# Gathers further ahead, a longer ring of outputs and an earlier first tile in an attention and mixture-of-experts kernel

## What was changed

- RING goes from 16 to 32 and YRING from 4 to 8. The 16 new places for gathered rows lie in SBUF that the attention uses until its end: 11 in the queries' buffer of batch 7 (free after the last score, so gather 16 waits for `s_ps` = 96), 5 in half of `pt` (free after the last weighing of values, so gather 27 waits for `pv_ps` = 24). The eight outputs lie in the other part of `pt`.
- After send j, gathers are issued up to 32 + 2(j+1)/3 instead of 16 + 6(j+1)/7. The number of sends (79) and of gathers (79) stays.
- The transposed rows go through bank 0 (free since the last row maximum of the attention) and DVE copies them (L1390 of the new file) instead of ACT. The transposes of tile 0 come inside batch 7, and gate-up of tile 0 right after the last weighing of values. Context and output projections of batch 7 all use banks 6 and 7 and are spread over the first tiles.
- ACT stages the weights of tiles 0 and 1 before the last copy of the attention, one of the two staging buffers now being in the former routing buffers (`choice`, one tensor for what were eight). A one-element silu ahead of the tiles makes ACT load its silu table there. The last two loads of expert weights have a semaphore of their own (`last_experts_in`), waited for ahead of tile 1.
- The expert numbers are worked out on DVE in batch 6 instead of at the start of batch 7.
- PE, ACT and DVE run all 79 tiles written out, without the loop. On PE the reading of an expert's number moves from ahead of gate-up to behind the transposes.

```diff
-    RING = 16
-    YRING = 4
+    RING = 32
+    YRING = 8
...
-        wst = late[:, 0:2 * KC * 2 * F].rearrange("p (b c f) -> p b c f", b=2, c=KC)
+        stage = [choice[:, 0:2 * KC * F], late[:, 0:2 * KC * F]]
+        wst = [home.rearrange("p (c f) -> p c f", c=KC) for home in stage]
...
+                if j == 16:
+                    pool.wait_ge(s_ps, NB * B)
+                if j == 27:
+                    pool.wait_ge(pv_ps, 3 * B)
...
-                while have < min(MT, RING + (j + 1) * 6 // 7):
+                while have < min(MT, RING + (j + 1) * 2 // 3):
...
+            weigh_v(B - 1, 2)
+            tile_gate_up(0)
+            tile_xT(1)
+            context(B - 1, 1)
             transpose_context(B - 1, 0)
-            project_out(B - 1, 0)
-            pe.wait_ge(experts_in, 16 * N_EXP)
-            pe.wait_ge(tile_e_ready, 1)
+            pe.wait_ge(experts_in, 16 * (N_EXP - 2))
+            pe.wait_ge(last_experts_in, 32)
+            for j in range(1, MT):
+                tile_gate_up(j)
+                if j + 1 < MT:
+                    tile_xT(j + 1)
+                if j == 1:
+                    project_out(B - 1, 0)
+                if j == 2:
+                    transpose_context(B - 1, 1)
+                if j == 3:
+                    project_out(B - 1, 1)
+                tile_down(j - 1)
+            tile_down(MT - 1)
...
+            act.wait_ge(tile_e_ready, 1)
+            act.wait_ge(experts_in, 16 * (N_EXP - 2))
...
+            first = [expert(0), expert(1)]
+            for j in range(2):
+                stage_weights(j, first[j])
+            keep_context(B - 1, 1)
+            act.activation(std0[:, 0:1], var_e[:, 0:1], ACT.Silu)
+            keep_cxt(B - 1, 0)
+            for j in range(MT):
+                tile_silu(j)
+                if j == 0:
+                    act.wait_ge(last_experts_in, 32)
+                if j == 2:
+                    keep_cxt(B - 1, 1)
+                if j + 2 < MT:
+                    stage_weights(j + 2, expert(j + 2))
...
+            tile_xT(0)
+            for j in range(MT):
+                if j + 1 < MT:
+                    tile_xT(j + 1)
+                if j == 0:
+                    normalise_context(B - 1, 1)
+                tile_h(j)
+                if j == 1:
+                    add_out(B - 1, 0)
+                if j == 3:
+                    add_out(B - 1, 1)
+                if j:
+                    tile_y(j - 1)
+            tile_y(MT - 1)
```

More of the change, by code:

```diff
@@ L836, in expert @@
[L836 to L855, removed]
-                                   wdn[:, bass.ds(e * FC + c, 1), :], start=(c == 0), stop=(c == FC - 1))
-                mm.then_inc(dn_ps, 1)
-            def tiles(base, turn, first, n=RING):
-                for u in range(n):
-                    j = base + u
-                    if not (first and u == 0):
-                        e = expert(j - 1)
-                    tile_gate_up(j, u % 2)
-                    if not (n == REST and u == n - 1):
-                        tile_xT(j + 1, (u + 1) % RING, turn * 16 + (32 if u == RING - 1 else 16))
-                    if not (first and u == 0):
-                        tile_down(j - 1, (u + 1) % 2, e)
-                    if first:
-                        last_output(u)
@@ L1013, in load_experts @@
                 dst = wdn[:, rows, :] if which == 2 else wgu[:, rows, which * F:(which + 1) * F]
-                act.dma_start(dst, src).then_inc(experts_in, 16)
+                landed = last_experts_in if b == B - 1 and which < 2 else experts_in
+                act.dma_start(dst, src).then_inc(landed, 16)
             def write_rows(t):
@@ L1050, in batch, with expert, stage_weights, tile_silu @@
                         keep_context(b, 0)
+            def expert(j):
+                return act.value_load(tile_e[0:1, j:j + 1], min_val=0, max_val=E - 1)
+            def stage_weights(j, e):
+                act.activation(stage[j % 2], wgu[:, bass.ds(e * KC, KC), :].rearrange("p c f -> p (c f)"), ACT.Copy
+                               ).then_inc(w_staged, 1)
+            def tile_silu(j):
+                act.wait_ge(gu_ps, j + 1)
+                act.activation(hh[:, j % 2, :], bank[:, 2 + j % 2, 0:F], ACT.Silu).then_inc(silu_ready, 1)
@@ L1368, in batch @@
                         route(b, s)
+                    if b == 6 and s == 7:
+                        tile_ends()
+                    if b == 6 and s == 8:
+                        tile_experts()
                     if b == 5 and s == 9:
@@ L1413, in tiles @@
-            def tiles(base, turn, first, n=RING):
-                for u in range(n):
-                    tile_h(base + u, u % 2)
-                    if first:
-                        if u == 0:
-                            normalise_context(B - 1, 1)
-                        if u == 2:
-                            add_out(B - 1, 1)
-                    if not (first and u == 0):
-                        sent = (u - 1) // YRING * 16
-                        tile_y(base + u - 1, (u - 1) % RING,
-                               None if first and u - 1 < YRING else turn * (RING // YRING * 16) + sent)
```

192 lines of the change are left out of this document (85 added, 107 removed).

## What the kernel has to compute

```python
x = L0_attn_x                                  # (8, 256, 256): 2048 rows
xn = _layernorm(x, axis=-1)
x = x + attn(xn) + ffn(xn)

# attn: 16 query heads of 16, one shared key and value head, causal softmax, output projection
# ffn, with 16 experts, 4 chosen per row:
logits = jnp.einsum('td,ed->te', xt, w_router)
probs = jax.nn.softmax(logits, axis=-1)
top_w, top_e = jax.lax.top_k(probs, TOP_K)
top_w = top_w / jnp.sum(jnp.abs(top_w), axis=-1, keepdims=True)
for e in range(N_EXPERTS):
    coeff = jnp.sum(jnp.where(top_e == e, top_w, 0.0), axis=-1)
    h = jax.nn.silu(xt @ w_gate[e]) * (xt @ w_up[e])
    out = out + coeff[:, None] * (h @ w_down[e])
```

## Where the time went without the edit

| | |
|---|---|
| time, median of 3 runs | 451.53 us (451.21 to 452.33) |
| the profiled execution's own time | 451.44 us |
| its span in the trace | 449.4 us |
| PE busy | 394.5 us, 88% |
| POOL busy | 300.6 us, 67% |
| ACT busy | 240.1 us, 53% |
| DVE busy | 203.7 us, 45% |

### One profiled run, no edit

One profiled execution on the slowest core, in us unless ns is written; L12 is line 12 of the kernel. 1 busy time (PEld: TensorE's weight loads), 2 busy tenths in 40 slices (PEclk: granted clock), 3 DMA queues, 4 the chain that ended last, 5 costly groups with the idle time before them and its releaser, 6 DMA issues.

```text
span 449.4 us, 8252 instructions
## 1 busy us (share of the span) xinstructions
PE 394.5 (88%) x2477; PEld 299.4 (67%) x2478; DVE 203.7 (45%) x514; ACT 240.1 (53%) x440; POOL 300.6 (67%) x323
## 2 busy tenths in 40 slices
PE   3997789889999998999999999999999998898900
PEld 1343335455455544899999999889898978787800
DVE  5777788898997751233323222222222222222200
ACT  4775034567675775666555565655655654445300
POOL 7999101049994482068888888888888888888730
PEclk9999557999999999999999999999999998989975
DMA  7399997799787799144555444555445554554136
GB/s 226 126 221 245 205 239 148 165 175 222 148 190 173 236 262 330 38 75 81 76 80 80 84 69 75 84 76 78 74 75 75 87 71 86 82 73 64 27 59 128
DMA packets 54190, 57.33 MB, mean 128 GB/s; under 512 B 11456, under 2 KB 49008, under 8 KB 53904
## 3 DMA queue, kind: packets, MB, share of 16 engines
q0 software_dynamic: 15440, 21.51, 29.0%
q1 hardware_dynamic: 25760, 22.83, 22.7%
q10 hardware_dynamic: 12960, 12.62, 10.6%
HBM read 37.40 MB, written 23.33 MB: 135 GB/s over the span
## 4 chain that ended last, share of the span: by engine, by line
PE 31%; POOL 18%; issue 18%; DMA 13%; DVE 12%; ACT 2%; SPq 1%; POOLq 0%; ACTq 0%; DVEq 0%
PE bank L845 8%; POOL ks L573 6%; DVE pmax L1190 5%; PE bank L720 5%; PE bank L651 4%; POOL odd_d L587 4%; POOL out_dram L587 4%; DMA odd_d<-late,slots 4%; PE bank L855 4%; PE bank L709 3%; DMA out_dram<-late,slots 3%; POOL late L573 2%; PE bank L748 2%; DMA qs_late<-q_d 2%; DMA qs_wgu<-nm 2%
## 5 line engine op out<-in xcount | busy, mean ns | idle before, releaser
L845 PEld LDWEIGHTS bank<-late 128*128 128x128 f32 x1264 | 152.9, 194 | 14.3 <-ACT late L1069 8.1
L845 PE MATMUL bank<-late 128*128 128x128 f32 x1264 | 158.0, 279 | 3.0 <-ACT late L1069 1.7
L1060 ACT ACTIVATE late<-wgu 128x1024 f32 x79 | 83.5, 1057 | 25.6 <-issue 25.6
L587 POOL DMA_INDIRECT out_dram<-late,slots x40 | 63.1, 1578 | 33.5 <-DVE late L1410 20.5
L983 ACT ACTIVATE pt<-bank 128x512 f32<-128x512 f32 x96 | 56.1, 599 | 52.1 <-PE bank L709 50.9
L855 PE MATMUL bank<-wdn,late 128*128 x316 | 82.8, 385 | 0.6 <-DVE late L1402 0.6
L1190 DVE TRANSPOSE_TENSOR_REDUCE pmax<-bank 128x16 f32<-128x512 f32 x96 | 66.1, 704 | 14.6 <-PE bank L651 13.8
L1065 ACT ACTIVATE late<-bank 128x256 f32<-128x256 f32 x79 | 30.3, 384 | 77.7 <-PE bank L845 77.6
L587 POOL DMA_INDIRECT odd_d<-late,slots x39 | 61.5, 1576 | 13.0 <-issue 11.0
L1402 DVE TENSOR_TENSOR late<-late,bank 128x256 f32<-128x256 f32 x79 | 32.9, 416 | 56.9 <-ACT late L1065 56.8
L855 PEld LDWEIGHTS bank<-wdn,late 128*128 128x128 f32 x316 | 54.3, 192 | 6.2 <-issue 1.9
(11 more groups left out here) (151 smaller groups left out, 432.1 us busy)
## 6 DMA issues: line engine op xcount, KB each, us to landing
qs_late<-q_d SPq DMA_DIRECT2D x40, 128.0 KB, 5.7
q_d<-early SPq DMA_DIRECT2D x16, 256.0 KB, 5.7
wgu<-in_L_ffn_w_gate_dram ACTq DMA_DIRECT2D x8, 512.0 KB
wgu<-in_L_ffn_w_up_dram ACTq DMA_DIRECT2D x8, 512.0 KB
wdn<-in_L_ffn_w_down_dram ACTq DMA_DIRECT2D x8, 512.0 KB
qs_wgu<-q_d SPq DMA_DIRECT2D x24, 128.0 KB, 5.7
xs<-in_L_attn_x_dram SPq DMA_DIRECT2D x4, 512.0 KB, 4.1
xn_d<-early SPq DMA_DIRECT2D x4, 512.0 KB, 4.4
```

The costliest lines, as they stand in the source:

```text
L587: pool.indirect_dma_start(odd_d if j % 2 else out_rows, bass.IndirectOffsetOnAxis(ap=slots[:, j:j + 1], axis=0), ys[:, j % YRING, :], None ...
L845: mm = pe.matmul(bank[:, 2 + buf, f * P:(f + 1) * P], wst[:, buf, c, f * P:(f + 1) * P], xT[:, buf, c, :], start=(c == 0), stop=(c == KC - 1))
L1060: act.activation(wst[:, buf].rearrange("p c f -> p (c f)"), wgu[:, bass.ds(e * KC, KC), :].rearrange("p c f -> p (c f)"), ACT.Copy).then_i ...
```

## Timing with the edit

The edit saved 4.8% of the run time.

The changed kernel takes 429.2 us (median of 4 runs, 427.19 to 431.09) against 451.93 us of the kernel before (451.21 to 452.66): a ratio of 0.952, 95% interval 0.948 to 0.956, 22.7 us less. The forecast was 430.5 us, with a range of 428.5 to 439.5.

What follows compares the result with a forecast made beforehand. POOL was taken to bound the tile stage; relieved, PE's last send at 408.1 plus 19.84 gives a span of 427.9, and 2.04 on top 430.0, stated as 430.5 us because two bounds lie close; range 428.5 to 439.5.

Steps and rivals of the forecast that it cites:

- What bounded the kernel before: Tile stage: POOL's sends and gathers, 3.07 us per tile against 2.87 of PE, set the time.
- Gathers into the idle stretch: POOL before the first send: sixteen gathers fill a 20.46 us wait, starting at 173.3; first send at about 195.0.
- The stock: Gathered rows waiting for PE: their lead melts from 67 us to about 5 us at the last gather, barely sufficing.
- The seam: Passage from attention to tiles: gate-up 0 at 176.3, gate-up 4 at about 190.0 against 192.35 before.
- The tail: After the last send is issued: its landing and the final merge take 19.84 us, as before.
- Two bounds within a microsecond: End of the tile stage: last send at 408.1 by PE, POOL by itself 407.0; forecast raised from 430.0 to 430.5 us.
- The rival that POOL stays the bound: Sends and gathers behind the first send each 0.05 us longer: 435 to 436 us; chance of POOL-paced 0.16.
- Outputs: DVE's writes into the output ring: four places would stall on sends as before; with eight that wait is gone.
- DVE's copy: Transposed rows copied by DVE instead of ACT: no cost, but no margin; each 0.05 us later costs 3.9 us.
- The register read on PE: Between transposes and down products, once per tile: taken as nothing, bound 0.59 us; sequencer at least 0.35 us ahead.
- The rival in which it isn't hidden at all: Expert-number reading on PE fully exposed in each tile: 46 us more, 476 us; chance of slower 0.05.
- What a measurement can tell: Timing of the whole kernel: changes above about 0.3% can be told from none.

Runs made afterwards that it cites:

- ring24: The changed kernel with 24 places for gathered rows instead of 32, so eight gathers instead of sixteen precede the first send (rate 7/9 per send): 437.9 us.
- ring16: The changed kernel with 16 places for gathered rows and the old gather rate of 6/7 per send, all else as changed: 450.4 us.
- yring4: The changed kernel with four places for outputs instead of eight, all else as changed: 429.8 us.
- reads5: The changed kernel with five readings of the expert's number on PE instead of one, ahead of the down products: 545.6 us (one run).
- reads3: The changed kernel with three readings of the expert's number on PE instead of one, ahead of the down products: 455.6 us (two runs).

## Looking back

### Why the prediction was right, and where it was not

- **What bounded the kernel before.** POOL's sum, not PE. Shown: ring24 and ring16 came out where 1.88 us a send and 1.39 us a gather behind the first send put them (437.9 for 438; 450.4 for 448 to 451), with PE, DVE and ACT as in the changed kernel.
- **Gathers into the idle stretch.** Right: they began at 173.95 (173.3 forecast) and took 20.83 us (20.8 to 22.2), and the first send came at 194.78 (195.0). The stock sufficed as forecast: the last gather was issued at 391.91, with 3 to 4 us to land, and its rows were wanted at 401.26.
- **The seam.** Gate-up 4 at 190.08 (190.0), the last gate-up at 402.34 (402.2), the last send at 408.18 (408.1). The first of these is closer than its working: 179.0 to 179.2 and 10.57 make 189.6 to 189.8, which was written as about 190.0, while gate-up 1 came at 179.46 and the next three tiles took 10.62. Against the old order it is worth 1.9 us at the same place where I had worked out 2.35.
- **The tail.** 428.3 - 408.18 = 20.1 us, against the 19.84 taken over. The time outside the span was 430.0 - 428.3 = 1.7 us, against 2.04. The two misses cancel, so that the profiled execution hit the summed 430.0 partly by luck.
- **Two bounds within a microsecond.** Right, and of more weight than I gave it: in one trace of the changed kernel PE ends last, in the other POOL. The waits of a send for the one two before it, absent from the stretch that I had read them in, appear when two sends stand side by side. The rival that POOL stays the bound holds in that execution, at 1.4 us and not at 5.
- **Outputs: a step that failed, without weight for the time.** I wrote that with four places DVE would stall as before. It doesn't. The waits of before recur because POOL falls behind by 0.2 us a tile. Nor does a longer ring help while that holds: ring16 has eight outputs, its DVE waits for no send, PE waits for gathered rows instead, and the time is that of before. With POOL at PE's pace, four places cost PE 1.25 us once, and eight cost nothing. The result didn't hang on it, as the change has eight.
- **DVE's copy.** No cost, as taken, but the margin was misread, because it was read at the weight load and not at the product. In the changed kernel the load follows the end of DVE's copy by 0.06 us (223.84 + 0.42 = 224.26, load at 224.32), as it followed ACT's by 0.04; so the load may well wait for the copy in both. The product of gate-up starts only 0.18 us behind its load in both (224.32 to 224.50; 195.04 to 195.22). In yring4 one gate-up did wait for its copy, and its product started 0.01 us behind the load (198.12, 198.13). A copy ends 0.24 us ahead of its gate-up in the steady stretch (224.26, 224.50), so this one, for a gate-up due at 196.98, was due to end at 196.74; it ended at 198.07, 1.33 us late, and PE lost 1.25. The difference of 0.08 us is an estimate of how much later a copy may end without cost. An earlier one gains nothing: in reads5 it ends 1.5 us ahead of the load, and the products start no sooner behind the down products (0.96 us, against 0.86). No run delayed the copy step by step.
- **The register read on PE.** Nothing, as taken; the 0.35 us by which I had the sequencer ahead was a lower bound, and far too low. It is over a microsecond ahead at that place while PE doesn't have to wait, shown by reads3, reads5 and the records of the reading. The 600 ns floor that the Trainium skill gives a tensor_load ("DMA: Bandwidth & Descriptors", Latency and other measured facts) agrees with the 0.56 measured. The rival in which it isn't hidden at all didn't come about, but its price was real: two more readings gave back all of the gain.
- **What a measurement can tell.** I had put it at 0.3%. The 95% intervals of these ratios are 0.4 to 0.8% to either side, so edits worth 1 or 2 us show in the traces and not in the times.

### What to carry to other kernels

A queue that is busy for 67% of the span can still be the bound of a stage: multiply its instructions behind the last thing that it must wait for, and compare with the trace. Then fill its idle stretch ahead of that wait with work that only needs places, and size the places until another engine's sum is reached; more should be worth nothing, which no run here tried. Waits for a ring's places behind a slow queue are a symptom: a longer ring gained nothing here while the queue was behind, and only 1.25 us of PE's time, not measurable in the whole, once it was relieved.

### What the runs showed that was not expected

- A register reading on PE costs 0.56 us of its sequencer (0.30 for the load, 0.15 and 0.02 for what follows it, and what lies between), and gate-up and transposes ahead of it (2.0 us of array time) hide about 1.3 us, unless PE has just waited for rows. Two readings more per tile turned a gain of 20 to 23 us into a loss of about 5.
- Behind the first send POOL's instructions took the same time although DVE had 79 copies more: 1.58 us a send and 1.08 us a gather in both traces. Ahead of the first send a gather took 1.00. Why it is shorter there isn't shown.
- Gather 16, which marks the end of the attention's scores, started between 170.6 and 175.2 us in these traces, although the edits leave the attention all but untouched. Differences of 1 to 2 us between the kernels could be read only inside one trace, from the last score on.
- The engine that a trace names for a wait can be the wrong one of two: in yring4 the only wait that cost PE time is a wait for a send, and it is put down to PE.
